# Two-step loop bodies in a layered attention stream, and a round's normalisation on ScalarE

**Profile.** One profiled execution on the slowest core, in us unless ns is written; L12 is line 12 of the kernel. 1 busy time (PEld: TensorE's weight loads), 2 busy tenths in 40 slices (PEclk: granted clock), 3 DMA queues, 4 the chain that ended last, 5 costly groups with the idle time before them and its releaser, 6 DMA issues.

```text
span 4431.3 us, 147857 instructions
## 1 busy us (share of the span) xinstructions
PE 4164.6 (94%) x51751; PEld 2901.7 (65%) x51751; DVE 3525.9 (80%) x7208; ACT 2841.5 (64%) x6406; POOL 2869.7 (65%) x3633
## 2 busy tenths in 40 slices
PE   6999998999999999999999999999999999788899
PEld 4777775666666666666666666666666666566665
DVE  4666667888888888888888888888889999577566
ACT  2555556777777767777776776777777777455322
POOL 2333337777777777777777777777778888455300
PEclk9999999999999999999999999999999999889699
DMA  2000010000000001000010000000010000000000
GB/s 86 7 6 7 7 35 16 11 10 11 24 21 10 10 11 31 14 9 10 10 35 12 9 11 25 19 12 9 11 28 17 9 10 7 18 13 12 3 7 12
DMA packets 162502, 69.25 MB, mean 16 GB/s; under 512 B 121556, under 2 KB 156128, under 8 KB 162016
## 3 DMA queue, kind: packets, MB, share of 16 engines
q1 hardware_dynamic: 162016, 62.05, 5.5%
HBM read 26.54 MB, written 2.10 MB: 6 GB/s over the span
## 4 chain that ended last, share of the span: by engine, by line
PE 77%; DVE 9%; issue 8%; POOL 3%; ACT 1%; SPq 1%; DVEq 0%; ACTq 0%; POOLq 0%; DMA 0%
PE pj L1542 13%; PE pp L1697 7%; PE pj L1549 7%; PE po L1634 6%; PE po L1617 4%; PE sc L1588 4%; PE pp L1572 4%; PE turn L1572 3%; PE pp L1601 3%; PE pj L1480 3%; PE pp L1438 2%; PE pp L1673 2%; DVE big L1108 2%; PE po L1453 2%; PE sc L1832 2%
## 5 line engine op out<-in xcount | busy, mean ns | idle before, releaser
L1542 PE MATMUL pj<-wqkv,xcT 128*128 128x512 f32 x1536 | 817.2, 614 | 86.9 <-issue 66.3
L632 POOL TENSOR_TENSOR qn<-qn,big 128x512 f32<-128x512 f32 x384 | 489.8, 1276 | 365.5 <-DVE big L1108 365.5
L793 ACT ACTIVATE big<-pj 128x512 f32<-128x512 f32 x768 | 464.6, 605 | 214.6 <-PE pj L1542 202.6
L1108 DVE TENSOR_TENSOR big<-pj,ropes 128x512 f32<-128x512 f32 x768 | 522.0, 680 | 0.0
L1114 DVE TENSOR_REDUCE ss<-big 128x8 f32<-128x512 f32 x768 | 515.5, 672 | 4.4 <-ACT big L793 4.4
L632 POOL TENSOR_TENSOR big<-big 128x512 f32<-128x512 f32 x384 | 485.8, 1275 | 19.2 <-DVE big L1108 19.2
L1697 PEld LDWEIGHTS pp<-wo,oT 128*128 128x128 f32 x3072 | 357.3, 191 | 156.1 <-issue 109.4
L627 POOL TENSOR_TENSOR e<-e,rc 128x512 f32<-128x512 f32 x384 | 401.0, 1044 | 71.7 <-DVE rc L1138 71.7
L1107 DVE TENSOR_TENSOR qn<-pj,ropec 128x512 f32<-128x512 f32 x384 | 261.9, 682 | 185.5 <-ACT big L793 123.7
L621 POOL TENSOR_TENSOR qn<-qn,ny 128x512 f32<-128x512 f32 x384 | 396.9, 1044 | 7.5
L621 POOL TENSOR_TENSOR big<-big,ny 128x512 f32<-128x512 f32 x384 | 396.8, 1044 | 7.5
(11 more groups left out here) (324 smaller groups left out, 9777.9 us busy)
## 6 DMA issues: line engine op xcount, KB each, us to landing
wqkv<-in_L_ffn_Wqkv SPq DMA_DIRECT2D x18, 512.0 KB, 3.6
xsd<-Y SPq DMA_DIRECT2D x192, 32.0 KB
xsd<-Y SPq DMA_DIRECT2D x384, 15.8 KB
xsf<-Y SPq DMA_DIRECT2D x96, 64.0 KB
xsf<-Y SPq DMA_DIRECT2D x192, 31.5 KB
xsx<-Y SPq DMA_DIRECT2D x64, 64.0 KB, 1.8
xsx<-CT SPq DMA_DIRECT2D x64, 64.0 KB, 1.9
wo<-in_L_ffn_Wo SPq DMA_DIRECT2D x6, 512.0 KB, 4.1
```

The costliest lines, as they stand in the source:

```text
L632: nc.gpsimd.tensor_tensor(U[a.par][i], U[a.par][i], t2b[i % 2], ALU.add).then_inc(sem("d_add"), 1)
L793: nc.scalar.activation(sqb[i % 2], pj[i % 2][:, :], ACT.Square).then_inc(sem("d_sq"), 1)
L1108: nc.vector.tensor_tensor(t2v, swapped, sin, ALU.mult).then_inc(sem("d_r"), 1)
L1542: mm(pj[i % 2][:, :], xcT[:, a.par, :], wqkv[:, i * 512:i * 512 + 512], start=True, stop=True).then_inc(sem("d_ch"), 1)
```

**Old kernel.**

| engine | busy us | share of the span | share of the ended-last chain |
|---|---|---|---|
| TensorE (PE) | 4164.6 | 94% | 77% |
| VectorE (DVE) | 3525.9 | 80% | 9% |
| GpSimd (POOL) | 2869.7 | 65% | 3% |
| ScalarE (ACT) | 2841.5 | 64% | 1% |
| issue | | | 8% |

**Task.**

```python
for i in range(DEPTH):                      # 6
    x = attn_layer(shift_tokens(x), Wqkv[i], q_scale[i], k_scale[i], Wo[i]) + x
    x = ffn_layer(shift_tokens(x), ln_g[i], ln_b[i], W1[i], b1[i], W2[i], b2[i]) + x

def attn_layer(x, Wqkv, qs, ksc, Wo):       # 16 heads of 64, window of 32
    q, k, v = heads(x @ Wqkv)
    q, k = rotary(l2norm(q) * qs), rotary(l2norm(k) * ksc)
    return merge(softmax(mask(8.0 * q @ k.T)) @ v) @ Wo

def ffn_layer(x, g, bln, W1, b1, W2, b2):   # inner width 341
    mu = x.mean(-1, keepdims=True)
    var = ((x - mu) ** 2).mean(-1, keepdims=True)
    xn = (x - mu) / jnp.sqrt(var + 1e-05) * g + bln
    a, gate = jnp.split(xn @ W1 + b1, 2, -1)
    return a * gelu(gate) @ W2 + b2
```

**Change tried.** The loop body goes from four steps to two, twelve times a layer. What a round kept in two alternating slots (its index, its half counts, its rows, `f_xcT`, the hidden `hT`) now goes by one slot, with the semaphore waits that follow from it. The normalisation moves from VectorE to ScalarE as scale times rows plus shift; the shift, minus the mean times the inverse deviation, is made by two new operations of GpSimd.

```diff
-        f_xcT = sb("f_xcT", [P, 2, FT * P])
+        f_shift = sb("f_shift", [P, 2, FT])
+        f_zero = sb("f_zero", [P, FT])
+        f_xcT = sb("f_xcT", [P, FT * P])
...
-                c = one(p - 3, NT, 4)
-                body(Pass([one(p - q, NT, 4) for q in range(LAGS)], [one(p // 2 - q, NF, 2) for q in range(ROUND_LAGS)],
+                c = one(p - 3, NT, 2)
+                body(Pass([one(p - q, NT, 2) for q in range(LAGS)], [one(p // 2 - q, NF, 1) for q in range(ROUND_LAGS)],
                           p % 2, in_po=c.g, **more))

             def inside(l, last):
-                with eng.Fori(0, (NT - SEAM) // 4) as i:
-                    for p in range(SEAM, SEAM + 4):
+                with eng.Fori(0, (NT - SEAM) // 2) as i:
+                    for p in range(SEAM, SEAM + 2):
                         moving(l, p, i, last=last)
...
-                past(sp, "f_xn", g - 1)
+                past(sp, "f_xn", g)
...
                         nc.gpsimd.tensor_tensor(rstd[:, 0:FT], m2[:, 0:FT], nhalf[:, 0:FT], ALU.pow).then_inc(sem("f_rstd"), 1)
+                        nc.gpsimd.tensor_tensor(f_shift[:, 0, :], f_zero[:, :], dif[:, 0:2 * FT:2], ALU.subtract).then_inc(sem("f_rstd"), 1)
+                        past(pool, "f_rstd", r.g * 3 + 2)
+                        nc.gpsimd.tensor_tensor(f_shift[:, 1, :], f_shift[:, 0, :], rstd[:, 0:FT], ALU.mult).then_inc(sem("f_rstd"), 1)
...
                 outT(1)
                 x = p.odd_round(2)
                 if x:
+                    past(act, "f_rstd", x.g * 3 + 3)
+                    past(act, "f_xnT", x.g)
+                    for i in range(FT):
+                        last = nc.scalar.activation(fxn[:, 128 * i:128 * i + 128], xsf[:, x.par, i, :], ACT.Identity, scale=rstd[:, i:i + 1], bias=f_shift[:, 1, i:i + 1])
+                    last.then_inc(sem("f_xn"), 1)
...
-                    past(act, "f_h", x.g * 3 - 3)
-                    nc.scalar.activation(f_xcT[:, x.par, :], pt_[:, 0:2 * P], ACT.Identity, scale=fg[:, 0:1], bias=fg[:, 1:2]).then_inc(sem("f_xT"), 1)
+                    past(act, "f_h", x.g * 3)
+                    nc.scalar.activation(f_xcT[:, :], pt_[:, 0:2 * P], ACT.Identity, scale=fg[:, 0:1], bias=fg[:, 1:2]).then_inc(sem("f_xT"), 1)
...
                         if j == 0:
-                            past(dve, "f_y", h.g - 1)
+                            past(dve, "f_y", h.g)
...
-                if x:
-                    past(dve, "f_rstd", x.g + 1)
-                    past(dve, "f_xnT", x.g)
-                    for i in range(FT):
-                        last = nc.vector.tensor_scalar(fxn[:, 128 * i:128 * i + 128], xsf[:, x.par, i, :], dif[:, 2 * i:2 * i + 1], rstd[:, i:i + 1], ALU.subtract, ALU.mult)
-                    last.then_inc(sem("f_xn"), 1)
```

More of the change, by code:

```diff
@@ L346, in known, with one @@
             def known(k, **more):
-                def one(j, n, m):
-                    return Tile(j, j % m, j % 2, j // 2) if 0 <= j < n else None
-                body(Pass([one(k - i, tiles, NT) for i in range(LAGS)], [one(k // 2 - i, rounds, NF) for i in range(ROUND_LAGS)],
+                def one(j, n, m, slots):
+                    return Tile(j, j % m, j % slots, j // slots) if 0 <= j < n else None
+                body(Pass([one(k - i, tiles, NT, 2) for i in range(LAGS)], [one(k // 2 - i, rounds, NF, 1) for i in range(ROUND_LAGS)],
                           k % 2, in_po=min(max(k - 3, 0), tiles), **more))
             def moving(l, p, i, **more):
-                def one(j, m, k):
-                    return Tile(l * m + j + k * i, (j + k * i) if p < NT else j % m, j % 2, l * (m // 2) + (j // 2) + (k // 2) * i)
-                c = one(p - 3, NT, 4)
-                body(Pass([one(p - q, NT, 4) for q in range(LAGS)], [one(p // 2 - q, NF, 2) for q in range(ROUND_LAGS)],
+                def one(j, m, slots):
+                    k = 2 * m // NT
+                    return Tile(l * m + j + k * i, (j + k * i) if p < NT else j % m, j % slots, l * (m // slots) + (j // slots) + (k // slots) * i)
+                c = one(p - 3, NT, 2)
+                body(Pass([one(p - q, NT, 2) for q in range(LAGS)], [one(p // 2 - q, NF, 1) for q in range(ROUND_LAGS)],
                           p % 2, in_po=c.g, **more))
             def inside(l, last):
-                with eng.Fori(0, (NT - SEAM) // 4) as i:
-                    for p in range(SEAM, SEAM + 4):
+                with eng.Fori(0, (NT - SEAM) // 2) as i:
+                    for p in range(SEAM, SEAM + 2):
                         moving(l, p, i, last=last)
@@ L575, in _ @@
             nc.gpsimd.memset(tiny[:, 0:1], 1e-24)
+            nc.gpsimd.memset(f_zero[:, :], 0.0)
             nc.gpsimd.memset(tiny[:, 1:2], -1e-24)
@@ L730, in _ @@
         def _(act):
-            head_start(act, "l_Vc", "l_xc", "l_kq", "l_ex1", "l_ex2", "l_C1", "l_C2", "l_oc", "x_xc", "x_e", "x_c0", "x_oc", "d_xc", "d_sq", "d_cl", "d_ln", "d_rn", "d_vc", "d_tc", "d_e", "d_pc", "d_oc", "f_gl", "f_xT")
+            head_start(act, "l_Vc", "l_xc", "l_kq", "l_ex1", "l_ex2", "l_C1", "l_C2", "l_oc", "x_xc", "x_e", "x_c0", "x_oc", "d_xc", "d_sq", "d_cl", "d_ln", "d_rn", "d_vc", "d_tc", "d_e", "d_pc", "d_oc", "f_gl", "f_xT", "f_xn")
             act.wait_ge(s_ld, NLOAD)
@@ L986, in _ @@
             head_start(dve, "norm_st", "norm_ag", "z_ready", "l_y", "l_gs", "l_c1", "l_rc1", "l_t1", "l_t2", "l_mx1", "l_mx2", "l_sb1", "l_sb2", "l_res", "x_ev", "x_m", "x_r", "x_c1", "x_res", "d_r", "d_ss", "d_mx", "d_sub", "d_sm", "d_rc", "d_res",
-                       "f_xn", "f_hT", "f_st", "f_ag", "f_mv")
+                       "f_hT", "f_st", "f_ag", "f_mv")
             dve.wait_ge(sem("x_loaded"), 2 * 16)
@@ L1633, in hidden @@
                         for k in (1, 0):
-                            last = mm(f_hid[j][0:m, (1 - k) * 256:(1 - k) * 256 + 256], fw1[:, k * FI + o:k * FI + o + m], f_xcT[:, h.par, :], start=True, stop=True)
+                            last = mm(f_hid[j][0:m, (1 - k) * 256:(1 - k) * 256 + 256], fw1[:, k * FI + o:k * FI + o + m], f_xcT[:, :], start=True, stop=True)
                         last.then_inc(sem("f_h"), 1)
```

**Forecast.** The prediction took TensorE, without slack in the looped steps, to bound the kernel. From 4431 us it took 105 for jumps, gave back 10 and took 5 for VectorE's relief: 4331 us, range 4305 to 4365 us.

**After the run.** The edit saved 2.3% of the run time.

The changed kernel took 4334.19 us, the median of four runs (4329.64 to 4339.59), against 4435.42 us for the kernel before in the same comparison (4428.71 to 4443.62): a ratio of 0.9771, with a 95% interval of 0.9749 to 0.9794. The prediction was 4331 us. The profiled execution took 4331.42 us, with a span of 4329.6 us.

The account below looks back on a forecast made before the run.

Parts of the forecast that it names:

- That TensorE binds the loop: In a layer's 24 looped steps, TensorE has no slack: busy for all 15.00 us of a step, VectorE for 14.08.
- That the break at every fourth step is code fetched after the jump: At the start of TensorE's loop body, idle of 2.04 and 2.20 us is code fetched anew; the instruction queue moves 0.15 MB.
- That a body of half the length stays: TensorE's two-step attention body, about 810 instructions, stays as the cross attention's some 1,100 do, so its jumps are free.
- The size: 30 jumps at 3.5 us: In the layers' loops, five jumps a layer, 30 in all, at about 3.5 us each, give a gain of 105 us.
- the one taken as the pattern: The jump between two body starts 64.36 us apart, against 60.86 us for twice an undisturbed pair: about 3.5 us.
- The 10 us given back: Some 10 us off the gain, for shorter gaps at jumps and new breaks where the loop ends and fresh code follows.
- The 5 us for VectorE's relief: Normalisation is off the path in the loop; VectorE's relief of 1.2 us a round may bring 5 us at the seams.
- The other side: Slower case: the new body is fetched on each pass, 36 more jumps at 3.5 us, about 4557 us; chance of slower 0.07.
- The sum: Whole kernel: 4431 - 105 + 10 - 5 = 4331 us, range 4305 to 4365 us.

**Why the prediction was right, and which terms were mis-sized.**

The main cause of the gain is TensorE's own code at the jumps of the layers' loop. In the kernel before, TensorE had work inside a body of four steps with hardly a gap but those that follow from the jump, and 27 of the 30 jumps back cost it 3.9 us on average, 105.3 us together. With a body of two steps no jump costs anything: pairs of steps take 30.43 us (30.57 in the last layer), and after the first pass through a layer's loop the instruction queue moves no packet in it. Four-step code put back on TensorE alone brought the time from 4334.19 to 4429.98 us, or from 0.9771 to 0.9978 of the kernel before.

- **That TensorE binds the loop.** Right. It was busy for all 15.07 and 15.36 us of the two steps after the change, and the next engine for 13.53.
- **That the break at every fourth step is code fetched after the jump.** Right. The nine instruction packets in 64 us vanish with the two-step body and come back when TensorE alone has four steps, with 375 packets over the kernel in place of 132. The Trainium skill, in "Runtime: NRT & Kernel Launch" under "Instruction fetch mechanics", says that a taken branch to code outside the current two-page window forces a DMA fetch before the engine can go on. On the fetch the traces agree: 2.04 and 2.20 us of idle at two jumps of the kernel before, and 0.15 MB in nine packets between them. On the window they don't: two of that section's blocks of 256 instructions would be 512, an estimate from this section of the Trainium skill, and the new body of about 810 matmuls and loads was repeated without a packet, so here the measurement decides.
- **That a body of half the length stays.** Right, and this was the step on which the sign hung: the cross attention's loop ahead, with about 1,100 matmuls and weight loads in its body, ran without a break and without an instruction packet, and the new body has about 810. It was confirmed from the other side: a body of four steps with the scores left out, about 1,100 matmuls and loads, paid at none of its 30 jumps. The same section of the Trainium skill gives TensorE room for 2,048 instructions. The runs don't confirm that figure: four full steps are about 1,600 matmuls and loads, some 1,700 with the waits and counts that the trace lists between them, and were fetched anew at 27 of 30 jumps. What the runs show is that bodies of about 1,100 matmuls and loads stay and that bodies of about 1,600 mostly do not.
- **The size: 30 jumps at 3.5 us.** The product came out, 105 us forecast and 105.3 measured, but its factors did not. 27 jumps paid, since three of the last layer's five were free, and the mean price was 3.9 us, since the one taken as the pattern was among the cheaper. At 18 of the 27, TensorE's granted clock was 1.00 behind the break and the step ran 2.9 to 3.8 us long; at nine it was 0.64 to 0.68 over 4.8 us, and the step ran 4.5 to 5.5 us long. That the two errors cancelled was luck.
- **The 10 us given back.** It was to go to jumps with shorter gaps and to new breaks where a loop ends and fresh code follows. The size came out, the place did not: the four jumps from one layer to the next became dearer, 30.0 us of excess in place of 18.6, and the other steps gained 3.6. The breaks expected at the loop's end did not come there: the first full step behind the loop took 15.36 us in every layer but the last, as inside it.
- **The 5 us for VectorE's relief.** Not shown. With the loop alone and VectorE still normalising the kernel took 4338.41 us, and with the normalisation moved too 4334.19; the 4 us lie within the spread of either, and beside the kernel before of their own comparisons the ratios are 0.977 and 0.9771. With four-step loops, the change without its loop was worth about 11 us (ratio 0.9974, 0.9961 to 0.9987), which holds the single slots too. Either way it is about a tenth of the whole at most. In the traces, 4.2 us were gained in the stages ahead of and behind the steps instead, which this term had not meant.
- **The other side.** The rival by which the kernel would be slower, a short body that is fetched on each pass after all, did not come true: none of the 66 jumps inside the layers was paid. A body of twelve steps on TensorE showed that a long body pays mostly by the jump, six jumps for 23.4 us, 3.9 each, and some more in small breaks between them; it took 4369.4 us.
- **The sum.** The forecast change was 105 - 10 + 5 = 100 us. The traces give 105.3 - 11.4 + 3.6 + 4.2 = 101.7. The mechanism carries the first term; that the whole comes within 3 us is partly luck, since the smaller terms agree in size and not in what they stand for.

Left open: why the breaks at the jumps between layers grew to some 3.9 us in the changed kernel, where they were 2.1 to 2.4 us before and 2.3 to 2.5 us with the loop alone; and why the stages behind the loop, which no run altered, took 638 to 654 us from one kernel to another.

**What to carry to other kernels.**

Where an engine without slack shows an unexplained idle time at the first instruction of a loop's body, look whether the instruction queue moves packets in that stretch: if so, either a body short enough to stay or one so long that it jumps rarely can be cheaper than one in between. Here a body of four steps on TensorE took 4429.98 us, one of twelve 4369.4, and one of two 4334.19. A loop elsewhere in the same trace, with a body of known length, tells whether the shorter body will stay. Price a break from step to step and over many of them, not by its gap alone: the gaps here were about 2.1 us and the price 3.9.

**What was not expected of the hardware.**

**A break can cost clock as well.** Stretches of the kernel before behind two of its jumps (columns as above; the granted clock is the third number from the end):

```profile
1370.20:1375.00 4.80, 4.73 (x16) 3.10 (x17) 1.74 (x3) 1.24 (x3) 2.23 (x3) 0.66 0.01 3
...
1500.40:1505.00 4.60, 4.52 (x21) 3.26 (x22) 2.27 (x4) 2.54 (x5) 3.37 (x4) 1.00 0.01 4
```

The first stands behind 2.40 us of idle, the second behind 2.04. Behind the first the granted clock was 0.66 of full speed on average; the first projection took 2.07 us there against 1.12, and the step was 20.35 us long in place of 15.36. In the changed kernel, behind the break of 3.72 us at 1283.27, it was at the lower level (1.2 GHz) for the whole stretch:

```profile
1283.20:1288.00 4.80, 4.73 (x12) 3.25 (x13) 1.74 (x3) 1.25 (x2) 0.84 (x2) 0.50 0.03 5
```

Taken behind each of the 27 paid jumps in this way, over 4.8 us, the clock was 1.00 at 18, with an excess of 2.9 to 3.8 us, and 0.64 to 0.68 at nine, with 4.5 to 5.5 us. So a jump has two prices, and the mean of 3.9 us depends on how many of the breaks are followed by the lower clock; with four steps put back on every engine it was four of 27, and the mean 3.7. The length of the idle time doesn't tell the two apart: it was 1.93 to 2.32 us ahead of the 18 and 2.00 to 2.40 ahead of the nine.

**The edge is sharp and lies between nearly equal bodies.** The same four steps paid at all 25 jumps of the first five layers, at two of five in the last layer of the kernel before and with four steps put back on every engine, and at none of five there with four steps on TensorE alone. The last layer's loop is a copy of its own in which the layer's number is a constant; whether the few instructions that this saves or the place of the copy makes the difference is not shown.
